# Sorted tokens in 32 home tiles and 7 overflow tiles, expert weights loaded early and held

## The diff under test

Every expert owns one tile (its first 128 tokens); seven further tiles take what overflows, in the order of the experts. The weights of the 32 experts are loaded by expert number into buffers as they come free: 16 from the start of the co-attention, eight over the turned context, eight over the similarities. The seven overflow tiles reuse early slots, loaded by SyncE through an expert number in a register, between the token loads of groups 4 and 5. Tokens come in groups of four tiles on SyncE's queue, and outputs are stored there in groups of four, the last in pairs. The gate and up weights become the stationary operand, so the hidden values come out transposed, and their transposes and copies are gone. The loop is unrolled; the places are computed with a scan of five steps.

```diff
+        extra1 = (TOKENS - 1) // P
+        tiles1 = experts1 + extra1
...
+        xs_in = spare[:, 3 * inter1:3 * inter1 + XS_SLOTS * DIM].rearrange("p (s n) -> p s n", s=XS_SLOTS)
+        per_expert = 3 * inter1
+        def weight_slots(region, n):
+            return [region[:, i * per_expert:(i + 1) * per_expert] for i in range(n)]
+        slots_early = weight_slots(v_flat, 9) + weight_slots(q_parts[:, :, :].rearrange("p a n -> p (a n)").bitcast(F32), 2)\
+            + weight_slots(probs[:, 8:12, :].rearrange("p a n -> p (a n)"), 2)\
+            + weight_slots(qbufs[:, :, :].rearrange("p a n -> p (a n)").bitcast(F32), 1)\
+            + weight_slots(spare[:, 3 * inter1 + XS_SLOTS * DIM:KPAD // 2], 1) + weight_slots(after[:, 16 * P:KPAD // 2], 1)
+        slots_keys = weight_slots(c_T, 8)
+        slots_sims = weight_slots(sims, 8)
+        expert_slot = slots_early + slots_keys + slots_sims
+        assert len(expert_slot) == experts1
+        def weights_of(j):
+            return expert_slot[j] if j < experts1 else slots_early[j - experts1]
...
-            sp.wait_ge(S["f_ready"], 1)
-            sp.wait_ge(S["experts_ready"], 1)
-            def load_tile(j, slot):
-                e = expert_of(j, mybir.EngineType.SP)
-                sp.wait_ge(S["down_done"], j + 1)
-                sp.dma_start(wgu[:, slot, 0:inter1], rt_gate[bass.ds(e, 1), :, :].rearrange("a p n -> p (a n)"))\
-                  .then_inc(gate_up_loaded[slot], 16)
-                sp.dma_start(wgu[:, slot, inter1:2 * inter1], rt_up[bass.ds(e, 1), :, :].rearrange("a p n -> p (a n)"))\
-                  .then_inc(gate_up_loaded[slot], 16)
-            def store_ring(i):
-                sp.wait_ge(S["y_copied"], RING * i + RING + 2)
-                sp.dma_start(y_sorted[bass.ds(i * (RING * P), RING * P), :].rearrange("(k p) n -> p k n", p=P),
...
-            for k in range(RING):
-                load_tile(k, k)
+            def load_expert(dst, source, done):
+                wg, wu, wd = source
+                sp.dma_start(dst[:, 0:inter1], wg).then_inc(done, 16)
+                sp.dma_start(dst[:, inter1:2 * inter1], wu).then_inc(done, 16)
+                sp.dma_start(dst[:, 2 * inter1:3 * inter1].rearrange("p (b n) -> p b n", b=blocks1), wd).then_inc(done, 16)
+            def of_expert(e):
+                return rt_gate[e], rt_up[e], rt_down[e].rearrange("(b p) n -> p b n", p=P)
+            def of_tile(i):
+                e = expert_of(i, mybir.EngineType.SP)
+                return (rt_gate[bass.ds(e, 1), :, :].rearrange("a p n -> p (a n)"),
+                        rt_up[bass.ds(e, 1), :, :].rearrange("a p n -> p (a n)"),
+                        rt_down[bass.ds(e, 1), :, :].rearrange("a (b p) n -> p (a b) n", p=P))
+            for e in range(len(slots_early)):
+                load_expert(expert_slot[e], of_expert(e), early_loaded)
+            sp.wait_ge(S["sim_ready"], STEPS * TT + 1)
+            for e in range(len(slots_early), len(slots_early) + len(slots_keys)):
+                load_expert(expert_slot[e], of_expert(e), keys_slots_loaded)
+            sp.wait_ge(S["p_ready"], STEPS * TT)
+            for e in range(len(slots_early) + len(slots_keys), experts1):
+                load_expert(expert_slot[e], of_expert(e), sims_slots_loaded)
+            def load_tokens(g):
+                a, b = g * XS_GROUP, min((g + 1) * XS_GROUP, tiles1)
+                if g >= 2:
+                    sp.wait_ge(S["xt_ready"], a - XS_GROUP)
+                c = a % XS_SLOTS
+                sp.dma_start(xs_in[:, c:c + b - a, :], xs_sorted[a * P:b * P, :].rearrange("(k p) n -> p k n", p=P))\
+                  .then_inc(xs_loaded[g % 2], 16)
+            def store_outputs(a, b):
+                sp.wait_ge(S["y_copied"], b)
+                sp.dma_start(y_sorted[a * P:b * P, :].rearrange("(k p) n -> p k n", p=P), c_nat[:, a:b, :])\
+                  .then_inc(S["y_stored"], 16)
             sp.wait_ge(S["scattered"], 16 * TT)
-            sp.dma_start(xs_in[:, :, :], xs_sorted[0:RING * P, :].rearrange("(k p) n -> p k n", p=P))\
-              .then_inc(S["first_tokens"], 16)
-            with sp.Fori(0, tiles1 // RING - 1) as i:
-                for k in range(RING):
-                    load_tile(RING * i + RING + k, k)
-                store_ring(i)
-            store_ring(tiles1 // RING - 1)
+            groups = -(-tiles1 // XS_GROUP)
+            load_tokens(0)
+            load_tokens(1)
+            for g in range(2, groups):
+                load_tokens(g)
+                if g == 4:
+                    sp.wait_ge(S["experts_ready"], 1)
+                    for i in range(extra1):
+                        sp.wait_ge(S["down_done"], i + 1)
+                        load_expert(slots_early[i], of_tile(i), extra_loaded[i])
+                store_outputs((g - 2) * XS_GROUP, (g - 1) * XS_GROUP)
+            for a in range((groups - 2) * XS_GROUP, tiles1, 2):
+                store_outputs(a, min(a + 2, tiles1))
...
-            pool.wait_ge(S["experts_ready"], 1)
-            with pool.Fori(0, tiles1 // RING) as i:
-                for k in range(RING):
-                    j = RING * i + k
-                    pool.wait_ge(S["down_done"], j + 1)
-                    pool.sem_inc(S["pool_slot_free"], 1)
-                    e = expert_of(j, mybir.EngineType.Pool)
-                    pool.dma_start(wd[:, k, :, :], rt_down[bass.ds(e, 1), :, :].rearrange("a (b p) n -> p (a b) n", p=P))\
-                        .then_inc(down_loaded[k], 16)
-            pool.wait_ge(S["y_stored"], 16 * (tiles1 // RING))
+            stores = (tiles1 - 1 - (tiles1 - 1) % XS_GROUP) // XS_GROUP - 1
+            stores += -(-(tiles1 - stores * XS_GROUP) // 2)
+            pool.wait_ge(S["y_stored"], 16 * stores)
             for t in range(TT):
                 pool.indirect_dma_start(turned[:, t * P:(t + 1) * P], None, y_sorted,
                                         bass.IndirectOffsetOnAxis(ap=slot_of[:, t:t + 1], axis=0))\
...
             gate_up(0, 0, 0)
-            gate_up(1, 0, 1)
-            pe.wait_ge(S["route_const"], 4)
+            pe.wait_ge(S["route_const"], 3)
             pe.wait_ge(S["gates1_ready"], 1)
-            pe.matmul(ps[:, 6, 0:TT * experts1], tri[:, :], gates[:, :, :].rearrange("p t e -> p (t e)"), start=True, stop=True)
             pe.matmul(ps[:, 7, 0:TT * experts1], ones[:, :], gates[:, :, :].rearrange("p t e -> p (t e)"), start=True, stop=True)\
               .then_inc(S["rank_ready"], 1)
+            pe.matmul(ps[:, 6, 0:TT * experts1], tri[:, :], gates[:, :, :].rearrange("p t e -> p (t e)"), start=True, stop=True)\
+              .then_inc(S["rank_ready"], 1)
+            gate_up(1, 0, 1)
             gate_up(2, 1, 0)
             gate_up(3, 1, 1)
...
-            def turn_tokens(j, slot, k, turn_):
-                pe.wait_ge(gate_up_loaded[slot], 48 * turn_ + 32)
+            def turn_tokens(j):
+                g = j // XS_GROUP
+                if j % XS_GROUP == 0:
+                    pe.wait_ge(xs_loaded[g % 2], 16 * (g // 2 + 1))
+                if j >= 2:
+                    pe.wait_ge(S["xt_copied"], j - 1)
+                pe.transpose(ps[:, 6 + j % 2, 0:P], xs_in[:, j % XS_SLOTS, :], ident[:, :]).then_inc(S["xt_ready"], 1)
+            def tile_gate_up(j):
+                if j == 0:
+                    pe.wait_ge(early_loaded, 48 * len(slots_early))
+                if j == len(slots_early):
+                    pe.wait_ge(keys_slots_loaded, 48 * len(slots_keys))
+                if j == len(slots_early) + len(slots_keys):
+                    pe.wait_ge(sims_slots_loaded, 48 * len(slots_sims))
+                if j >= experts1:
+                    pe.wait_ge(extra_loaded[j - experts1], 48)
                 pe.wait_ge(S["xt_copied"], j + 1)
-                pe.transpose(ps[:, 6 + k % 2, 0:P], xs_in[:, slot, :], ident[:, :]).then_inc(S["xt_ready"], 1)
-            def tile_gate_up(j, slot, k, turn_):
-                pe.wait_ge(gate_up_loaded[slot], 48 * turn_ + 32)
-                pe.wait_ge(S["xt_copied"], j + 3)
+                if j >= 3:
+                    pe.wait_ge(S["t_hd_ready"], j - 2)
+                w = weights_of(j)
+                for b in range(2 * blocks1):
+                    last = pe.matmul(ps[:, j % 3, b * P:(b + 1) * P], w[:, b * P:(b + 1) * P], xsT_t[j % 3], start=True, stop=True)
+                last.then_inc(S["t_gu_ready"], 1)
+            def tile_down(j):
                 pe.wait_ge(S["t_hd_ready"], j + 1)
-                pe.matmul(ps[:, k % 2, :], xsT_t[k % 2], wgu[:, slot, :], start=True, stop=True).then_inc(S["t_gu_ready"], 1)
-            def turn_hidden(j, k):
-                pe.wait_ge(S["t_hd_ready"], j + 3)
-                pe.wait_ge(S["ht_copied"], j + 1)
+                if j >= 2:
+                    pe.wait_ge(S["y_copied"], j - 1)
+                w = weights_of(j)
                 for blk in range(blocks1):
```

(188 more changed lines are left out.)

39 lines of the change are left out of this document (14 added, 25 removed).

## What the kernel has to compute

```python
logits = x @ gate_w
topk_ids = jnp.argmax(logits, axis=-1)
scores = jax.nn.sigmoid(jnp.max(logits, axis=-1))[:, None]
xs = x * scores
tokens_per_expert = jnp.zeros((E,), jnp.int32).at[topk_ids].add(1)
order = jnp.argsort(topk_ids)
sorted_x = xs[order]
g = ragged_dot(sorted_x, routed_gate_w, tokens_per_expert)   # 32 x (128 x 256)
u = ragged_dot(sorted_x, routed_up_w, tokens_per_expert)     # 32 x (128 x 256)
d = ragged_dot(silu(g) * u, routed_down_w, tokens_per_expert)  # 32 x (256 x 128)
out = x + shared_out + d[argsort(order)]
```

## Where the time went without the edit

| what | value |
|---|---|
| time, median of 3 runs | 1824.79 us (1823.4 to 1824.85) |
| the profiled execution: its time, its span | 1829.32 us, 1827.7 us |
| busy: TensorE, VectorE, ScalarE, GpSimd | 94%, 71%, 62%, 5% of the span |
| DMA over 1731 to 1797 us | 235 GB/s, engines 0.78 busy |
| granted clock 1722 to 1731, 1731 to 1797 us | 0.55, 0.96 |
| chain at the end, last product to gather | ends 1808.05; first gather issue 1811.94 us |

### Its profile

How to read it: one execution, slowest core, us unless ns; L and a number is a source line. 1 busy time by engine, 2 the same in 40 slices (tenths; PEclk the granted TensorE clock), 3 DMA queues, 4 the chain that set the end, 5 groups by cost and what they waited for, 6 DMA issues and landing times.

```text
span 1827.7 us, 27877 instructions
## 1 busy us (share of the span) xinstructions
PE 1708.9 (94%) x9558; PEld 698.4 (38%) x9558; DVE 1306.8 (71%) x1784; ACT 1129.0 (62%) x2273; POOL 96.5 (5%) x309
## 2 busy tenths in 40 slices
PE   5799999999999999999999999998799899997595
PEld 2422222222222222222222223322577577777353
DVE  4978888888888888888888887771466665664453
ACT  3467777777777777777777776677333455552131
POOL 1000000000000000000000000000001000000332
PEclk8899999999999999999999999999699899997698
DMA  3131120220211202202112020004011000000284
GB/s 108 30 44 16 15 25 6 27 23 6 26 15 16 25 6 27 23 6 26 14 17 25 5 27 4 3 1 136 19 39 40 1 1 1 1 1 1 92 251 152
DMA packets 57815, 59.40 MB, mean 32 GB/s; under 512 B 13513, under 2 KB 52761, under 8 KB 56073
## 3 DMA queue, kind: packets, MB, share of 16 engines
q1 hardware_dynamic: 49491, 48.91, 14.3%
q0 software_dynamic: 2432, 6.30, 1.1%
q10 hardware_dynamic: 5760, 2.49, 0.5%
HBM read 31.67 MB, written 6.44 MB: 21 GB/s over the span
## 4 chain that ended last, share of the span: by engine, by line
PE 87%; DVE 5%; issue 3%; ACT 2%; DMA 1%; SPq 1%; POOL 0%; POOLq 0%; ACTq 0%; DVEq 0%
PE ps L700 22%; PE ps L693 21%; PE ps L619 18%; PE ps L860 5%; PE ps L841 5%; PE ps L803 3%; PE ps L780 3%; PE ps L849 2%; PE ps L953 1%; ACT probs L1098 1%; DVE step_max L1303 1%; PE ps L968 1%; PE ps L635 1%; PE ps L570 1%; PE ps L959 0%
## 5 line engine op out<-in xcount | busy, mean ns | idle before, releaser
L1303 DVE TENSOR_REDUCE step_max<-ps 128x2 f32<-128x1024 f32 (+1 forms) x832 | 963.6, 1201 | 212.7 <-PE ps L619 212.7
L1098 ACT ACTIVATE probs<-ps 128x512 f32<-128x512 f32 x1632 | 842.5, 606 | 284.8 <-PE ps L693 284.7
L619 PE MATMUL ps<-kbufs,qbufs 75*128 75x512 bf16 (+1 forms) x1664 | 492.9, 378 | 17.1 <-DVE step_max L1303 10.3
L693 PE MATMUL ps<-qbufs,kbufs 78*128 78x512 bf16 x1632 | 499.5, 382 | 3.3 <-ACT probs L1098 1.4
L700 PE MATMUL ps<-probs,v 128*9 128x512 f32 x3264 | 436.1, 596 | 0.0
L693 PEld LDWEIGHTS ps<-qbufs,kbufs 78*128 78x128 bf16 x1632 | 123.8, 96 | 534.0 <-ACT probs L1098 424.6
L619 PEld LDWEIGHTS ps<-kbufs,qbufs 75*128 75x128 bf16 x1664 | 161.5, 98 | 176.1 <-issue 17.7
L1438 DVE COPY probs<-ps 128x512 f32<-128x512 f32 (+1 forms) x104 | 69.8, 671 | 85.1 <-PE ps L849 85.0
L700 PEld LDWEIGHTS ps<-probs,v 128*9 128x9 f32 x3264 | 49.4, 88 | 168.5 <-ACT probs L1098 143.5
L1153 ACT COPY k_parts<-ps 128x512 f32<-128x512 f32 (+1 forms) x104 | 59.2, 570 | 82.9 <-PE ps L841 82.7
L860 PE MATMUL ps<-kbufs,probs 128*128 128x128 f32 (+1 forms) x816 | 109.0, 277 | 0.1
(11 more groups left out here) (226 smaller groups left out, 878.4 us busy)
## 6 DMA issues: line engine op xcount, KB each, us to landing
kbufs<-k_parts SPq DMA_DIRECT2D x45, 306.0 KB
v<-L_ffn_routed_gate_w_dram SPq DMA_DIRECT2D x40, 128.0 KB, 3.0
v<-n_L_ffn_routed_up_w_dram SPq DMA_DIRECT2D x40, 128.0 KB, 3.7
v<-L_ffn_routed_down_w_dram POOLq DMA_DIRECT2D x40, 128.0 KB, 3.8
kbufs<-in_L_ffn_We_dram SPq DMA_DIRECT2D x62, 64.0 KB, 1.9
xs_sorted<-zeros SPq DMA_DIRECT2D x1, 2560.0 KB, 17.1
y_sorted<-kbufs SPq DMA_DIRECT2D x5, 512.0 KB, 4.8
kbufs<-in_ctx_dram SPq DMA_DIRECT2D x2, 1152.0 KB
```

The lines of the kernel that those rows point to most:

```text
L619: last = pe.matmul(ps[:, 3 + t, 0:w], qbuf[n % 3][0:ROW_SHIFT, t * P:(t + 1) * P], kbuf[h % 3][0:ROW_SHIFT, s * BANK:s * BANK + w], start= ...
L693: pe.matmul(ps[:, bank_of(place), :], kbuf[(n // 2) % 3][0:ROWS, t * P:(t + 1) * P], qbuf[n % 3][0:ROWS, :], start=True, stop=True).then_i ...
L1098: act.activation(probs[:, u % SLOTS, :], ps[:, bank_of(place), :], ACT.Exp, scale=SCALE)\
L1303: dve.tensor_reduce(step_max[:, n % 2, 2 * pair:2 * pair + 2, s], ps[:, 3 + 2 * pair:5 + 2 * pair, 0:w], AX.X, ALU.max)\
```

## On the chip

The edit saved 0.83% of the run time.

| | before | after |
|---|---|---|
| median time | 1824.82 us (1823.4 to 1830.7, 4 runs) | 1811.05 us (1808.42 to 1811.99, 4 runs) |
| profiled execution: its time, its span | 1829.32, 1827.7 us | 1811.99, 1810.2 us |
| busy: TensorE, VectorE, ScalarE, GpSimd | 94%, 71%, 62%, 5% | 94%, 71%, 62%, 4% |
| slots known (`slot_of` written) to first token transpose | 23.76 us (1706.39 to 1730.15) | 15.50 us (1704.16 to 1719.66) |
| first token transpose to end of the last product | 77.90 us (to 1808.05) | 72.60 us (to 1792.26) |

The ratio of the times is 0.9917, with an interval of 0.9896 to 0.9938: 13.8 us less by the medians. The last three rows cut both traces at the same events, and their differences are 8.3, 5.3 and 1.7 us, 15.3 together.

The account below looks back on a forecast made before the run. In the expert part, TensorE was taken to set the loop's pace and transfers its start. Start 6.5, loop 4.4 and last store about 0.5 us were summed to 11.5 us less, so 1813 us, range 1804 to 1820.

Parts of the forecast that it names:

- three terms: Last tenth of the kernel, the experts: start 6.5 us, loop 4.4 us, shorter last store about 0.5 us gained.
- the pause: Before tile 20: TensorE runs dry about 9 us because its tokens are loaded behind the seven overflow experts on SyncE's queue.
- The start of the tiles: From scatter to first tile: no weight issues ahead of a halved token load, tiles start near 1723.5, 6.5 us earlier.
- The loop: First transpose to last product: 73.5 us instead of 77.9, 4.4 us less, with the new wait counted in.
- A tile: One step of the expert loop on TensorE: about 1.45 us, 1.5 with waits; 39 tiles make 58.5 us.
- The slow restart: TensorE just after running dry in the loop: it restarts slowly, costing 2 us.
- The seven experts: Overflow weights between token loads four and five: about 2.05 us each with three issues, holding SyncE's queue 14.5 us.
- The end: After the last product: a shorter last store gains about 0.5 us.
- The arithmetic of the slots: Ahead of the scatter: loses two wide operations and gains a scan, counted as even.
- the rival: Expert loop: every token group comes 2 us late; eight groups with slowed clock cost 16 us, 1829 us; no chance given.
- The other side, a gain of 20 us: Expert loop: overflow issues overlap better than counted, and the gain is 20 us; no chance given.

## Review

### Why the prediction was right

The prediction gave 1813 us, 11.5 us less than before; measured were 1811.05, 13.8 less. It named three terms, and each went its way. One of its terms, the pause, came nearer than its own figures make it.

**The start of the tiles is the main cause: 8.3 of the 15.3 us that the stages gained.** It was put at 6.5 us: from the moment the token slots are known, the first token transpose came after 15.50 us instead of 23.76. Before, SyncE issued sixteen weight transfers ahead of the first token load, which went out 5.4 us after the scatter's last issue and landed beside weights in 6.5 us; after, it went out 1.3 us after and was used in 3.0. So 4.1 us were gained ahead of the load, 3.5 in it, and 0.6 in the scatter's own issues. With the order alone changed in the kernel before, tokens ahead of weights, the start gained just 2.7 us, as the first tile then waited for its weights. With the first eight experts' weights in the new kernel loaded only once the slots were known, the start lost just 1.4 us of its 8.3. So little of the start comes from loading weights hundreds of microseconds early. What carries it, as far as the runs show, is that a tile's expert is fixed: in that last run the issues needed no computed number and no register, began as soon as the slots were written, and were through before the scatter landed. Two smaller differences are not separated from this: the first token load is half as large (with the order alone changed, the 512 KB load landed in 4.9 us), and GpSimd no longer issues down weights right behind the scatter.

**The tiles came faster, and the new pause took most of that back.** The loop was put at 73.5 us instead of 77.9 and took 72.6. A tile was put at 1.5 us and took 1.45; with the tokens made stationary again, a tile took 1.63 us and the loop 80.2, so the swap of the operands is worth 7.6 us. Without the swap the new loop is slower than the old one, by 2.3 us, because of the pause. The pause before tile 20, behind the 21 overflow weight transfers on SyncE's queue, was put at 9 us and was 10.95. The slow restart was put at 2 us: the two tiles after the pause took 4.53 us instead of 2.90, so it was 1.6.

Pause and restart together, 12.6 us, are more than the swap gains. That the loop is shorter all the same comes from a third piece, some 10 us by estimate: the loop with the tokens stationary, 80.2 us, less its pause of 9.73 and its restart of 2.6, is 67.9, against 77.9 before. Before, the steps from tile to tile took 1.84 us on the mean and 1.71 where nothing disturbed them; in the new loop nearly all steps outside the pause are alike (1.63 us with the tokens stationary), and there is one tile less. The prediction took the old loop whole and built the new one from its products, so it counted this piece without naming it; no run shows which part of the change brought it.

With the overflow transfers issued by GpSimd, one expert every three tiles, the loop took 61.5 us and the kernel 1800.35, 10.2 us less than the new kernel beside it.

**The sizes that were off, and the luck.**

- The pause of 9 us does not follow from the prediction's own figures: 14.5 us of issues and 4 us to landing, less 12 us of tiles, make 6.5. Measured from the token load ahead of the weights, the load for tile 20 went out 17.9 us later and was used 3.6 us after that, while TensorE had work for 10.5 us; that makes the 10.95. So the 9 came near partly by luck.
- The seven experts were to hold the queue 14.5 us and held it 15.4. Four of them took 2.06 to 2.09 us, as reckoned, but one issue alone took 1.63. In the run with the first eight experts loaded late no issue took more than 0.86 us, the queue was held 14.6 us, and the pause was still 10.28.
- The end, from the last product on, was put at 0.5 us and gained 1.7. The last store holds one tile instead of eight, and the first gather was issued 2.16 us after the last product instead of 3.89.
- The start was under-sized by 1.8 us. The scatter was counted to land 2 us after its last issue, and the token load went out 1.3 us after it; the scatter's issues took 0.6 us less; and the figures given, 1718.2 and 2 and 3 us, make 1723.2 and so 6.95 us, not 6.5. The arithmetic of the slots, counted as even, became 0.4 us shorter ahead of that.
- In the loop two misses cancel in part: without pause and restart it took 60.0 us, 2.5 less than the 62.5 allowed, and these two took 1.6 us more than the 11 allowed.

Start, loop and end came out 1.8, 0.9 and 1.2 us better than forecast: 15.3 us, where the three terms make 11.4. The medians' 13.8 lies between.

**The rival that did not come.** By the rival every token group was to land 2 us late, for 1829 us. In the steady stretches of the new kernel there is no such wait: four tiles at 1.45 us leave 5.8 us, and the loads have a median of 3.1 us to landing. It did come where a burst of weights shared the moment: with GpSimd issuing all seven experts at once, the tokens of tile 16 were used 7.4 us after their issue, and TensorE waited 2.64 us. The other side, a gain of 20 us if the overflow issues overlapped better, did not come in the new kernel either; with GpSimd issuing them it did and more, 1799.68 us against 1827.0 for the kernel before beside it.

The Trainium skill, "DMA: Bandwidth & Descriptors", section "Issuing engines are not separate DMA queues", says that transfers from any engine run on the same 16 DMA engines and interleave, and that issuing from several engines saves only issue time, which is usually small against the transfer. The first half agrees with the 7.4 us. Of the second, it was issue time that was saved here too, but not a small one: 15.4 us of issuing stood ahead of a load of some 3 us, and moving the 21 issues to another engine took 8.7 us off the loop.

### What to carry to other kernels

A transfer waits not only for data but for every issue ahead of it on its queue, here 15.4 us of them: where a batch of issues stands between two loads that the inner loop needs, count the issues, with their register reads, against the time until the next load is needed, and move or spread the batch if it is longer. Where a tile's owner can be fixed in advance, its weights need neither a computed number nor a register; here the tiles started 8.3 us earlier, and only 1.4 us of that hung on loading the first weights long ahead. A saving per tile on the busy engine is worth its full size only as long as the loads keep up; here 7.6 us of it and an 11 us pause stood in the same loop. Where the mean step of a loop is longer than its undisturbed step, ask what lengthens it: here that was, by estimate, worth as much as the faster tile.

### What the runs showed that was not expected

- Reading an expert's number into a register, with the wait that stands beside it, held the issuing queue longer than one issue: three issues with it took 2.06 us an expert (1749.23 to 1751.29 in the kernel after), three without it 1.46 us (24 issues from 1699.55 to 1711.21, with the first eight experts loaded late), so 0.60 us against 0.49 an issue.
- TensorE's granted clock was 1.00, 2.4 GHz, ahead of the pause and 0.50, 1.2 GHz, in the 2.83 us behind it, after 10.95 us without a product; behind the idle time ahead of the first tile it was 0.54 over 5.34 us. The same eight records took 1.92 us at the lower rate and 1.06 at the higher. The Trainium skill, "TensorE: Matmul & The Clock Gate", section "What's actually happening", gives these two rates and ties them to recent activity. The trace agrees: the clock was low just behind the two idle stretches, and the ratio of 1.92 to 1.06 is 1.8.
- The time until the slots are known moved by 8.3 us over eight profiles, 1698.1 to 1706.4, with almost the same code ahead of it. A change of a few microseconds behind it is seen in the stages, not in one execution's total.
